# A graph attention layer on one core: the near scores' one-hot pattern turned on TensorE, and five more waits per chunk on GpSimd

**Trace summary.** One profiled execution on the slowest core, in us unless ns is written; L12 is line 12 of the kernel. 1 busy time (PEld: TensorE's weight loads), 2 busy tenths in 40 slices (PEclk: granted clock), 3 DMA queues, 4 the chain that ended last, 5 costly groups with the idle time before them and its releaser, 6 DMA issues.

```text
span 2006.7 us, 19820 instructions
## 1 busy us (share of the span) xinstructions
PE 923.7 (46%) x6252; PEld 662.8 (33%) x6252; DVE 1132.1 (56%) x3243; ACT 114.1 (6%) x239; POOL 1484.2 (74%) x1579
## 2 busy tenths in 40 slices
PE   2537545434543454345435543544355335433555
PEld 2425433322332333233323332333233223322335
DVE  7878655545554555455545554555455546554565
ACT  2420000000000000000000000000000000000002
POOL 7777777777777777777777777777777777777771
PEclk9858867766676676666666766666667666766676
DMA  8634322322232223222322232223222322232235
GB/s 230 175 81 124 92 59 60 82 69 60 59 91 61 60 59 89 62 60 60 92 59 59 60 91 60 59 60 92 60 60 65 86 60 60 62 89 60 60 69 133
DMA packets 73591, 157.08 MB, mean 78 GB/s; under 512 B 29092, under 2 KB 33712, under 8 KB 66832
## 3 DMA queue, kind: packets, MB, share of 16 engines
q1 hardware_dynamic: 22162, 99.02, 14.8%
q0 software_dynamic: 50208, 53.02, 14.6%
q10 hardware_dynamic: 1112, 3.73, 0.7%
HBM read 144.42 MB, written 9.80 MB: 77 GB/s over the span
## 4 chain that ended last, share of the span: by engine, by line
POOL 69%; issue 23%; PE 3%; DVE 2%; DMA 2%; ACT 0%; ACTq 0%; POOLq 0%; SPq 0%; DVEq 0%
POOL work L700 69%; PE p_s L948 1%; DMA er_run<-er_tab,er_idx 1%; DMA acc<-in_x 1%; DMA h_tab<-acc 1%; PE pt L937 0%; POOL er_run L714 0%; DVE acc L1267 0%; DVE acc L1265 0%; DVE work L1259 0%; DVE scaled L1257 0%; PE po L1088 0%; PE pt L1148 0%; DVE acc L1274 0%; PE po L1007 0%
## 5 line engine op out<-in xcount | busy, mean ns | idle before, releaser
L700 POOL DMA_INDIRECT work<-h_tab,srcI x1498 | 1413.9, 944 | 456.6 <-issue 456.3
L1215 DVE COPY elh<-work 128x16 f32<-128x16 f32 x196 | 37.4, 191 | 729.5 <-DMA work<-h_tab,srcI 728.5
L1023 PE MATMUL p_s<-ident,elh 128*32 128x128 f32 x196 | 50.6, 412 | 765.4 <-DVE elh L1215 765.4
L1088 PE MATMUL po<-scaled,work 128*65 128x64 f32 x3104 | 250.6, 257 | 79.3 <-issue 76.2
L1023 PEld LDWEIGHTS p_s<-ident,elh 128*32 128x32 f32 x196 | 25.7, 155 | 776.6 <-DVE elh L1215 772.8
L1088 PEld LDWEIGHTS po<-scaled,work 128*65 128x65 f32 x3104 | 245.3, 173 | 89.5 <-issue 88.7
L986 PE MATMUL p_s<-work,wpair 128*32 128x256 f32 x784 | 232.4, 463 | 15.6 <-DVE p_r L1493 14.0
L973 PE MATMUL pt<-ident,work 128*128 128x128 f32 x784 | 158.5, 354 | 61.2 <-DVE work L1220 59.7
L1575 DVE TENSOR_TENSOR acc<-acc,po 65x64 f32 x776 | 168.4, 217 | 28.2 <-DVE acc L1575 2.7
L973 PEld LDWEIGHTS pt<-ident,work 128*128 128x128 f32 x784 | 124.2, 184 | 89.9 <-DVE work L1220 84.3
L986 PEld LDWEIGHTS p_s<-work,wpair 128*32 128x32 f32 x784 | 99.8, 133 | 143.3 <-issue 63.7
(11 more groups left out here) (212 smaller groups left out, 949.3 us busy)
## 6 DMA issues: line engine op xcount, KB each, us to landing
work<-in_ea_t SPq DMA_DIRECT2D x49, 1024.0 KB, 6.1
ohT_i<-in_dst_n SPq DMA_DIRECT2D x49, 512.0 KB
work<-h_tab,srcI POOLq DMA_INDIRECT x1498
acc<-hT_tab SPq DMA_DIRECT2D x2, 1562.5 KB, 14.1
h_tab<-acc SPq DMA_DIRECT2D x1, 2887.5 KB
work<-in_x SPq DMA_DIRECT2D x1, 2800.0 KB
out<-work SPq DMA_DIRECT2D x5, 448.0 KB
acc<-in_x ACTq DMA_DIRECT2D x3, 672.0 KB
```

Source lines behind the costliest of these rows:

```text
L700: pool.indirect_dma_start(out=row, out_offset=None, in_=x if c < RAW else h_tab, in_offset=bass.IndirectOffsetOnAxis(ap=srcI[:, c, j, g:g ...
L1023: m = mm(sT_ps[:, j * P:(j + 1) * P], elh[:, c % 2, j, :, :].rearrange("p h g -> p (h g)"), ident[:, :], start=False, stop=True, skip_grou ...
L1088: m = mm(bank[0:F1, w0:w0 + H * WIN], edge[c % 2][:, j, g, :], scaled[:, j * CG + g, :, :].rearrange("p h w -> p (h w)"), start=(j == 0), ...
```

**Timings so far.**

| what | before |
|---|---|
| time, median of 3 | 2010.63 us |
| profiled execution, its own time | 2008.47 us |
| its span | 2006.7 us |
| busy: POOL / DVE / PE / ACT | 1484.2 / 1132.1 / 923.7 / 114.1 us |
| chain that ended last: POOL / issue / PE / DVE / DMA | 69% / 23% / 3% / 2% / 2% |
| first gather from `h_tab` starts | 94.46 us |
| the gather that waits for the first near scores starts | 121.93 us |
| gather of chunk 4 that waits for the turned exponentials of chunk 3 starts, after these were ready | 208.1 us, 203.5 us |
| HBM bytes moved by the DMA queues | 157.08 MB |

**Task.**

```python
h = jnp.maximum(_layernorm(x, axis=-1), 0.0)
h_edge = ((h[src] + edge_attr) @ W).reshape(-1, H, D)
h_node = (h @ W).reshape(-1, H, D)
el = jnp.einsum('ehd,hd->eh', h_edge, attn_l)
er = jnp.einsum('nhd,hd->nh', h_node, attn_r)
s = el + er[dst]
s = jnp.where(s > 0, s, 0.2 * s)
smax = jax.ops.segment_max(s, dst, num_segments=N)
ex = jnp.exp(s - smax[dst])
alpha = ex / jax.ops.segment_sum(ex, dst, num_segments=N)[dst]
ft = jax.ops.segment_sum(h_edge * alpha[..., None], dst, num_segments=N)
y = ft.mean(axis=1)
y = jax.nn.relu((y - y.mean(0)) / jnp.sqrt(y.var(0) + 1e-5) * gamma + beta)
return x + y
```

**Patch.** The load of `dst` over all partitions, the table `tgt` and the comparison on VectorE go. VectorE makes `onehot` of chunk c+1 right after `scaled` of chunk c (before: at the start of chunk c+1). TensorE turns its 32 windows with 8 transposes, four steps of two, into free columns of `p_m` and, for most chunks, of `p_m` and `p_q` in turn; ScalarE copies each step to `ohT`. The turn waits for the first half of the additions of chunk c. The near scores follow behind the last turn of the bonds. The pattern of the windows in `ohT` is ordered otherwise, and `own` with it. POOL gets five more waits in every chunk from 6 to 47. Functions that were never called with work (`load_cols`, `col_scores`) are dropped.

```diff
@@ keep_step_late (POOL)
+                elif not last and c > LEAD:
+                    if at == 6:
+                        pool.wait_ge(scores_made, c)
+                    elif at == 12:
+                        pool.wait_ge(p_ok, c)
+                    elif at == 21:
+                        pool.wait_ge(scaled_ok, c)
+                    elif at == 25:
+                        pool.wait_ge(sums_made, 2 * c - 1)
+                    elif at == 30:
+                        pool.wait_ge(sums_made, 2 * c)
@@ ScalarE
+            def copy_near(c):
+                if c:
+                    act.wait_ge(er_added, c)
+                for b in range(NB4):
+                    act.wait_ge(near_turned, NB4 * c + b + 1)
+                    nc.scalar.activation(ohT[:, b, :], near_bank(c, b), ACT.Copy).then_inc(near_copied, 1)
...
+                if c + 1 < NCH:
+                    copy_near(c + 1)
@@ TensorE
+        def near_bank(c, b):
+            return near_q if b % 2 and 0 < c < NCH - 1 else near_m
...
+            def near_turn(c):
+                pe.wait_ge(onehot_ok, c + 1)
+                if c:
+                    pe.wait_ge(sums_added, 2 * (c - 1) + 1)
+                if z_upto(c - 2) > 0:
+                    pe.wait_ge(zT_ok, z_upto(c - 2))
+                for b in range(NB4):
+                    if b and near_bank(c, b) is near_bank(c, b - 1):
+                        pe.wait_ge(near_copied, NB4 * c + b)
+                    elif b >= 2:
+                        pe.wait_ge(near_copied, NB4 * c + b - 1)
+                    for j in range(EPP):
+                        m = nc.tensor.transpose(near_bank(c, b)[:, j * P:(j + 1) * P],
+                                                onehot[:, j * CG + b * NB4:j * CG + (b + 1) * NB4, :].rearrange("p g w -> p (g w)"),
+                                                ident[:, :])
+                    m.then_inc(near_turned, 1)
...
             def near_scores(c):
                 pe.wait_ge(near_ok, c + 1)
+                pe.wait_ge(near_copied, NB4 * (c + 1))
...
                     if c + 1 < RAW:
                         bond_scores(c + 1)
-                    near_scores(c + 1)
+                    near_turn(c + 1)
                 if RAW <= c + 1 < NCH:
                     turn(c + 1, 3)
-                    col_scores(c + 1)
+                if c + 1 < NCH:
+                    near_scores(c + 1)
@@ SyncE, load_dst
                 if c >= 1:
-                    sp.wait_ge(er_added, c)
-                sp.dma_start(ohT_i[:, :, :].rearrange("p b e -> p (b e)"), dst_n[c]).then_inc(near_in, 16)
-                if c >= 1:
                     sp.wait_ge(drow_free, c)
@@ VectorE
             def make_near(c):
-                dve.wait_ge(near_in, 16 * (c + 1))
-                also(v.tensor_tensor(ohT, ohT_i[:, :, :], view(tgt[:, c * NB4:(c + 1) * NB4], [[1, NB4], [0, GROUP]]),
-                                     ALU.is_equal))
+                if c:
+                    dve.wait_ge(er_added, c)
...
                     for b in z_seen(c):
                         z_block(b, z_made, z_ok, zT_made)
-                    make_onehot(c)
...
                 if c + 1 < NCH:
+                    dve.wait_ge(scaled_ok, c + 1)
+                    make_onehot(c + 1)
                     make_near(c + 1)
                 if c == NCH - 2:
-                    dve.wait_ge(scaled_ok, c + 1)
-                    make_onehot(c + 1)
                     z_block(NZ - 5, z_made, z_ok, zT_made)
```

More of the change, by code:

```diff
@@ L112, in z_upto, with gnn_kernel @@
     return max(0, min(c - LAG + 1 + 2 * (c == NCH - 1), ZIN))
-def gnn_kernel(nc, x, src, dst, ea, w_l, gb_l, src_l, src_q, src_c, dst_l, dst_pad, dst_n, dst_r, base_l, base_q, base_o, ea_t, out):
+def gnn_kernel(nc, x, src, dst, ea, w_l, gb_l, src_l, src_q, src_c, dst_l, dst_pad, dst_r, base_l, base_o, ea_t, out):
     f32, i32, u8 = mybir.dt.float32, mybir.dt.int32, mybir.dt.uint8
@@ L154, in gnn_kernel @@
         scaled = sb("scaled", [P, CT, H, WIN])
-        ohT_i = sb("ohT_i", [P, NB4, GROUP], i32)
-        ohT = ohT_i[:, :, :].bitcast(f32)
+        ohT = sb("ohT", [P, NB4, GROUP])
         srcI = sb("srcI", [P, NCH, EPP, CG], i32)
@@ L253, in gnn_kernel @@
         g_mean, g_var = raw_mv[:, 0], raw_mv[:, 1]
-        base_b, base_4 = lend(NGP).bitcast(i32), lend(NCH, NB4).bitcast(i32)
+        base_b = lend(NGP).bitcast(i32)
         prod = view(scaled[:, :, :, :], [[CG * F, EPP], [F, CG], [1, F]])
@@ L294, in gnn_kernel @@
         fb_ps = p_m[0:F1, 64:64 + H]
-        tgt = p_m[:, 128:128 + NCH * NB4]
+        near_m, near_q = p_m[:, 128:128 + GROUP], p_q[:, 0:GROUP]
         iota = p_m[:, 512 - WIN:512]
@@ L320, in gnn_kernel @@
         bt_in = [sem(f"bt_in{i}") for i in range(2)]
-        near_in = sem("near_in")
         drow_in = sem("drow_in")
@@ L370, in gnn_kernel @@
         near_ok = sem("near_ok")
+        onehot_ok = sem("onehot_ok")
+        near_turned = sem("near_turned")
+        near_copied = sem("near_copied")
         bond_turned = sem("bond_turned")
@@ L545, in _ @@
             sp.dma_start(base_b, bass.AP(base_l.tensor, 0, [[0, P], [1, NGP]])).then_inc(base_in, 16)
-            for a in range(CG // NB4):
-                sp.dma_start(base_4[a * WIN:(a + 1) * WIN].rearrange("p c b -> p (c b)"),
-                             bass.AP(base_q.tensor, a * NCH * NB4, [[0, WIN], [1, NCH * NB4]])).then_inc(base_in, 16)
             sp.dma_start(rel_i[:, :], dst_l[:, :]).then_inc(dst_in, 16)
@@ L815, in _ @@
             raw_roots(1)
+            copy_near(0)
             act.wait_ge(lent_free, 1)
@@ L832, in z_keep_halves @@
                 kept.then_inc(zT_ok, 1)
[L834 to L844, removed]
             def chunk(c):
@@ L862, in chunk @@
                         z_keep_halves(b)
-                if COL_FIRST - 2 <= c < NCH - 2:
-                    load_cols(c)
+                if c + 1 < NCH:
+                    copy_near(c + 1)
             def root_table():
@@ L966, in turn @@
                     pe.wait_ge(e_ok, n - 1)
-                if k == NQ - 1 and col_tiles(c):
-                    pe.wait_ge(cols_ok, col_batches_upto(c)[0])
-                    pe.wait_ge(cols_dve_ok, col_batches_upto(c)[1])
                 for j in range(EPP):
@@ L973, in turn @@
                         m = nc.tensor.transpose(pt[n % 2][:, at:at + P], bt[c % 2][:, 2 * k + i, j * P:(j + 1) * P], ident[:, :])
[L974 to L978, removed]
                 m.then_inc(bond_turned, 1)
@@ L988, in bond_scores @@
                 m.then_inc(bond_scored, 1)
[L990 to L997, removed]
             def own_turn():
@@ L1007, in own_turn @@
                             m = mm(po[0][a * WIN:(a + 1) * WIN, c0:c0 + cs * NB4], er_run[0:n, q, :, hd],
-                                   view(ident[0:n, :], [[CG, cs], [1, NB4]], a * NB4), start=True, stop=True)
+                                   view(ident[0:n, :], [[CG, cs], [NB4, CG // NB4]], a), start=True, stop=True)
                 m.then_inc(own_turned, 1)
+            def near_turn(c):
[14 more added lines that the diff above has]
+                    m.then_inc(near_turned, 1)
             def near_scores(c):
                 pe.wait_ge(near_ok, c + 1)
+                pe.wait_ge(near_copied, NB4 * (c + 1))
                 for b in range(NB4):
@@ L1039, in _ @@
             own_turn()
+            near_turn(0)
             near_scores(0)
@@ L1183, in _ @@
             for r in range(CG // NB4):
-                step(v.memset(view(own[r * WIN:(r + 1) * WIN, 0, :], [[CG + 1, NB4]], r * NB4), 1.0))
+                step(v.memset(view(own[r * WIN:(r + 1) * WIN, 0, :], [[CG + NB4, NB4]], r), 1.0))
             step(v.memset(wz[:, :, :], 0.0))
@@ L1319, in _ @@
             step(v.tensor_copy(part[:, :], part_i[:, :]))
[L1320 to L1324, removed]
+            dve.wait_ge(base_in, 16)
             dve.wait_ge(drw_in, 16)
@@ L1364, in make_onehot @@
                                      view(rel[:, c], [[1, CT], [0, WIN]]), ALU.is_equal))
+                signal(onehot_ok)
             def make_near(c):
-                dve.wait_ge(near_in, 16 * (c + 1))
-                also(v.tensor_tensor(ohT, ohT_i[:, :, :], view(tgt[:, c * NB4:(c + 1) * NB4], [[1, NB4], [0, GROUP]]),
-                                     ALU.is_equal))
+                if c:
+                    dve.wait_ge(er_added, c)
                 v.tensor_tensor(er_st[:, :, :, :], view(er_all[:, :], [[1, NB4], [OC * NB4, H], [0, CG]], c // OC * OWC + c % OC * NB4),
@@ L1401, in _ @@
             make_near(0)
+            for i in range(2):
+                dve.wait_ge(hT_out[i], 32 * len(HT[i::4]))
+            make_onehot(0)
             scored(1)
@@ L1459, in _ @@
             last_base = []
[L1461 to L1473, removed]
             def chunk(c):
@@ L1584, in chunk @@
                             added.then_inc(sums_added, 1)
```

(7 more changed lines are left out.)

**After the run.** About level: a run takes 0.19% more time than it did.

The changed kernel takes 2013.89 us (median of 33 runs, 2011.45 to 2016.36), the kernel before 2009.98 us (33 runs, 2008.11 to 2011.33): the ratio is 1.0019, with a 95% interval of 1.0014 to 1.0025, so 3.9 us more. The time lies in the predicted range; 1.8 us over the kernel before had been forecast.

A forecast was written before the change was run, and what follows sets the result against it. POOL was taken to bound the kernel from first to last table gather, 1498 gathers of 944 ns plus 456.6 us idle; 2010.6 + 1.5 (end) + 0.3 (start) = 2012.4 us, range 2009.6 to 2016.0.

The forecast's parts named there:

- The change does not touch the gathers; in the middle chunks it lies beside the chain.: Middle chunks: work removed and added lies beside POOL's chain of 944 ns gathers, where TensorE idles about 18 us.
- The term of 0 for the middle chunks: Middle chunks: the changed work and the new waits were to add 0 to the time.
- The five waits cost 0.: POOL, middle chunks: the new waits look at work already done, tightest at gather 12 (1024.8 against 1028.6), so 0.
- At the start, 0 to 1 us because the first near scores come late.: Start: turn and copy put first near scores' end near 121, their gather starts at 121.9; 0 to 1 us.
- The catch-up behind the start keeps its margin.: Chunks after the start: each gains the turn, loses the comparison ahead of the scores; 4.5 us margin at chunk 4 holds.
- the strongest way to slower: Longer TensorE catch-up makes POOL wait some 5 us at chunks 4 and 5; 2017.5 us; slower by over 0.2%: chance 0.16.
- At the end, 1.5 us more from the serial turn, copy and near scores.: Tail: last far scores pushed from 1966.5 to 1968.1 us; 0 to 2.5 us more, likeliest 1.5.
- the sum: Tail on TensorE, 1954.5 to 1965.7: serial steps 4.6, bond turn 1.1, near scores up to 3.6, z block 1.9 us.

**Why the prediction was right on the range and wrong on the cause.**

**The main cause.** The change makes VectorE's one-hot pattern earlier, so that VectorE's work on a chunk's scores runs some 1.7 us earlier against POOL's gathers (the maximum of the two scans starts 7.54 instead of 9.24 us behind the chunk's first gather, median). In part of the chunks, this maximum (256 columns, two SBUF inputs) then starts 0.03 us before a gather does, and that gather takes 1.16 us instead of 0.94. POOL is the bound and nothing gives such time back. In the changed kernel's profile 17 of the 42 gathers concerned were long, 3.7 us, with 3.9 us more in the time; on another chip 25, 5.5 us, with 5.4 us more. The long gathers are counted in one execution each and the times are medians, so this shows a like size and is no exact sum. Side by side on that chip the kernel before took 2009.76 us, the changed one 2015.17, the kernel before with nothing but the one-hot pattern made early 2015.15, and the changed one with a comparison of 32 columns put on VectorE ahead of its work on the scores, which moved the maximum 0.5 us later and left no such gather long, 2010.21. The five waits put alone into the kernel before left it at 2008.20 against 2008.61 us (first chip).

**"The change does not touch the gathers; in the middle chunks it lies beside the chain."** This step failed. It was right that POOL waits for no one (its idle before the gathers is 456.4 us, as before) and that 1.25 us per gather is the bound. It took the gather's 944 ns for a constant, and in these traces it grows when a VectorE instruction with two SBUF inputs is under way at the gather's start. The term of 0 for the middle chunks measured some 4 us. (The 18 us for which TensorE was said to idle in each chunk are 22 in the trace of the kernel before, 40.0 less 17.7 busy; nothing hangs on it.)

**The five waits cost 0.** Right, shown by the run with these alone.

**At the start, 0 to 1 us because the first near scores come late.** The size was right and the reason wrong. The first near scores ended at 120.4 us, ahead of the gather at 122.8 that asks for them, after turn and copies from 112.5 to 116.6 us:

```profile
116.78 3.59 PE L1024 MATMUL p_s<-ohT,er_st 128*32 128x256 f32 x8 [0.56 <-ACT ohT L806]
```

What came 0.85 us later is the first gather from `h_tab`: a gather at 83.74 us was held 1.5 us by the subtraction that makes `rel` (1568 elements per partition, two SBUF inputs). The kernel before had the same subtraction meet the next indirect load, for 0.8 us. The other 0.16 us was there before that gather started (83.74 against 83.58 us).

**The catch-up behind the start keeps its margin.** Right: no pause of POOL before a gather of chunks 4 and 5 is over 0.33 us, so the strongest way to slower, 5 us of waiting there, did not come about.

**At the end, 1.5 us more from the serial turn, copy and near scores.** Wrong. The last far scores start 2.77 us after the start of the last gather, before 2.78 us. From the start of the turn to the end of the z block TensorE took 8.1 us where the sum had 11.2. Turn and copies of the last chunk took 3.9 us where 4.6 had been put, the near scores 2.75 where 3.6, the z block 1.14 where 1.94, and the turn of the bonds ran beside the last copy. The sum had taken rows of the low clock (granted 0.50, 1.2 GHz, in the kernel before's turn of the bonds and z block); in the changed kernel the first steps of the turn ran at 1.00 (2.4 GHz), the end of the turn and the near scores at a mean of 0.68 between the two levels, and the z block at 1.00. VectorE was free 1.17 us before the last data landed.

So the 1.8 us forecast was 1.5 us at the end, where at most 0.1 us was measured, and 0.3 us at the start, where 0.85 us came by another way, while the real cost sat where 0 had been put. That the time still fell into the range is luck: a term too much made up for part of the term that was missing. The same kernel on the other chip, at 1.0029 times the kernel before (1.0018 to 1.0040), lay in the median beyond the 0.2% that had been given a chance of 0.80.

**What stays open.** Moving the one-hot pattern alone cost nothing on one chip and 5.4 us on another. On the first, VectorE began to copy the data of a chunk's last gather 1.26 us after the start of gather 0 of the next (median), on the second 1.17 us, and the profiles had 5 and 19 long gathers with index 6. That data later by 0.09 us carry the maximum behind the gather's start fits, but it was not tried by itself, and each variant was profiled once on each chip. The 0.9 ns by which the other gathers of the changed kernel's first profile were further apart is not explained either; on the second chip they were not.

The Trainium skill bears on the cause. Its page "SBUF — State Buffer", section "Who interferes with whom", says that VectorE's second read port is GpSimd's, that the pair is an exclusive lock which the first to issue keeps, and that a VectorE instruction with two SBUF inputs contends with a GpSimd instruction that reads SBUF. The traces agree, with 0.03 us ahead (held, 1.16 us) against 0.07 us behind (not held, 0.94 us); which of the two was first cannot be read to 0.03 us (see the last section). The same section infers that such an instruction leaves the descriptor work of a GpSimd DMA alone; here the measurement decides, and the indirect loads, which take their indices from SBUF, are held: a product of 1024 columns with both inputs in SBUF, put into the changed kernel, made the gather that it met longer in 42 of 42 chunks, and the kernel took 2030.89 us.

**What to carry to other kernels.**

Where GpSimd issues gathers back to back and bounds the kernel, look at single gathers and not at their mean, and at what VectorE has under way when a long one starts. An instruction with two SBUF inputs is a risk of a few tenths of a microsecond each time; give it an input from PSUM where one is at hand (the same instruction was not run both ways, but 98 of 1024 columns with one input from PSUM held no gather), and expect that anything that moves VectorE's chain, even work taken away, moves its meetings with the gathers. A difference of 0.2% that comes from such meetings may be there on one chip and not on another (seen here on two), so compare on one chip and count the long gathers.

**What the runs showed of the hardware that was not expected.**

- A gather whose start falls inside a VectorE instruction with two SBUF inputs is held until about 1.04 ns times N after that instruction's start, plus 0.03 us, N being its elements per partition: for `rel` (1568, the gather 0.16 us behind) 1.5 us were measured and the formula gives 1.5; for the maximum (256, 0.03 us) 0.22 and 0.27; for the product (1024, 0.81 us) 0.28 and 0.29. It is an estimate from these rows. A gather that starts inside the instruction but later than that is not held, and leads under 0.05 us are a case of their own, as the next point shows.
- Which of the two is held is not settled by 0.02 to 0.04 us of lead. The maximum, 0.03 us ahead, held the gather each time, but three other instructions with two SBUF inputs in the kernel before, 0.02 to 0.04 us ahead, did not, and took 0.05 to 0.07 us longer themselves (timeline of the kernel before; where the gather started 0.09 us behind the first of these, in the changed kernel, it took 1.02 us and the instruction 0.29 us):

```profile
125.64 0.36 DVE L1409 TENSOR_TENSOR fold<-ident,fold 128x128 f32<-128x128 f32 x1
125.68 0.94 POOL L700 DMA_INDIRECT work<-h_tab,srcI  x1 [0.30 <-issue]
...
126.77 0.42 DVE L1415 SCALAR_TENSOR_TENSOR coffs<-coffs_t,coffs 49x256 int32<-49x256 int32 x1
126.92 1.08 POOL L700 DMA_INDIRECT work<-h_tab,srcI  x1 [0.30 <-issue]
```

- Two SBUF inputs are not the only case. An instruction with a scalar on 784 int32 elements, from SBUF to SBUF, made the indirect load that started 0.36 us into it take 1.09 us in the kernel before and 1.08 us in the changed one; one that started 0.48 us into it, in the run with the product of 1024 columns, took 0.97 us.
- Instructions of the same length with one input from PSUM never held one: 49 one-hot patterns of 1024 columns in the kernel before, 49 comparisons of `dst` as well.
- The distance between the maximum and the gather takes few values (0.03 ahead; 0.05 to 0.08, 0.2, 0.42 and 0.5 us behind) though VectorE's copies of the data start over a spread of 0.2 us. Small VectorE instructions next to a gather's start can be longer too (a scan of 16 elements took 0.23 instead of 0.16 us in some chunks, not in all), so the gathers seem to hold VectorE in their turn; how that makes just these values was not tried.
